# Summing the two expert outputs of a token: fewer additions on TensorE, a second load queue, and matmuls ahead

### What is the reference?

```python
# layer 0                                         # layer 1: the same sum with grouped top-2
top_vals, top_idx = jax.lax.top_k(gate_logits, 2)
top_w = jax.nn.softmax(top_vals, axis=-1)
for e in range(E):
    h = gelu(xf @ w1[e].T)
    out = out + comb_f[:, e:e + 1] * (h @ w2[e].T)
...
t = t + _L0_ffn_ref(_ln_t(t), ...)
x = _from_tokens(t, x)
```

### What was edited?

The groups with X added on TensorE are 2, 5, 8, 11, 14, 17 instead of all odd ones, so VectorE adds X in 12 groups instead of 9. The second choices of groups 2 to 17 are loaded by eight transfers of 256 KB issued by GpSimd, instead of by SyncE between the first choices. TensorE runs 7 matmuls whose results nobody reads (512 columns each) behind the last matmul of the experts.

```diff
+        self.s_got_p = [new(f"{L}_got_p{k}") for k in range(len(GOT) - 2)]
...
     def on_act(self, q):
-        return q % 2 == 1
+        return q % 3 == 2
...
         for k, n in enumerate(GOT):
-            for c in range(2):
-                sp.dma_start(self.got[:, q:q + n, c, :], ys[:, q:q + n, c, :]).then_inc(self.s_got[k], 16)
+            sp.dma_start(self.got[:, q:q + n, 0, :], ys[:, q:q + n, 0, :]).then_inc(self.s_got[k], 16)
+            if k < 2:
+                sp.dma_start(self.got[:, q:q + n, 1, :], ys[:, q:q + n, 1, :]).then_inc(self.s_got[k], 16)
             q += n
...
+    def gpsimd(self, pool):
+        ys = self.m["ys"][0:2 * TOK, :].rearrange("(s q p) d -> p q s d", s=2, p=P)
+        q = sum(GOT[0:2])
+        for k, n in enumerate(GOT[2:]):
+            pool.dma_start(self.got[:, q:q + n, 1, :], ys[:, q:q + n, 1, :]).then_inc(self.s_got_p[k], 16)
+            q += n
+
     def scalar(self, act):
...
-                act.wait_ge(self.s_got[arrives[g]], 32)
+                k = arrives[g]
+                act.wait_ge(self.s_got[k], 32 if k < 2 else 16)
+                if k >= 2:
+                    act.wait_ge(self.s_got_p[k - 2], 16)
...
     def tensor(self, pe):
         nc, sem, ident = self.nc, self.sem, self.m["ident"]
+        keep_warm(nc, self.m, 7)
...
             for s, count in stored:
                 pool.wait_ge(s, count)
+            combine.gpsimd(pool)
```

### What did one profiled run look like?

How to read it: one execution, slowest core, us unless ns; L and a number is a source line. 1 busy time by engine, 2 the same in 40 slices (tenths; PEclk the granted TensorE clock), 3 DMA queues, 4 the chain that set the end, 5 groups by cost and what they waited for, 6 DMA issues and landing times. The chain is left out here.

```text
span 1712.3 us, 27025 instructions
## 1 busy us (share of the span) xinstructions
PE 1434.0 (84%) x8026; PEld 976.3 (57%) x8027; DVE 1203.3 (70%) x1158; ACT 942.8 (55%) x1847; POOL 1194.5 (70%) x778
## 2 busy tenths in 40 slices
PE   7777777787667999999978777787787578999996
PEld 4333333333244999999965333333333255999995
DVE  5999999999966222222238999999999955444443
ACT  6888888888833111111138888888888722111012
POOL 3999999999963344444316999999999922555540
PEclk9999999999978999999988999999999978999998
DMA  6777778777838011111146778778877563111115
GB/s 180 173 176 173 159 170 176 166 162 174 179 117 350 29 37 37 37 37 37 28 151 147 163 171 176 165 162 177 176 157 170 124 250 118 50 46 46 49 43 178
DMA packets 73433, 227.59 MB, mean 133 GB/s; under 512 B 12080, under 2 KB 23728, under 8 KB 63920
## 3 DMA queue, kind: packets, MB, share of 16 engines
q1 hardware_dynamic: 63856, 199.81, 47.5%
q0 software_dynamic: 9536, 27.27, 4.9%
HBM read 188.04 MB, written 38.99 MB: 133 GB/s over the span
## 5 line engine op out<-in xcount | busy, mean ns | idle before, releaser
L650 DVE TENSOR_TENSOR_SCAN L_h<-ps,L_h 128x770 f32<-128x770 f32 x384 | 658.7, 1748 | 25.9 <-ACT ps L528 25.1
L747 POOL TENSOR_TENSOR L_h<-L_h,L_cbq 128x1536 f32<-128x1536 f32 x192 | 607.9, 3179 | 11.5 <-DVE L_h L650 11.5
L528 ACT ACTIVATE ps<-L_dwq,L_negA 128x384 f32<-128x384 f32 x768 | 413.1, 573 | 121.8 <-DVE L_h L650 117.8
L757 POOL TENSOR_TENSOR L_h<-L_dwq,L_cbq 128x1152 f32<-128x1152 f32 x96 | 292.3, 3045 | 19.6 <-DMA L_cbq<-cb_rows 19.6
L367 PE MATMUL ps<-L_h,same 128*32 128x384 f32 x1536 | 187.0, 512 | 73.9 <-POOL L_h L747 73.9
L1409 ACT ACTIVATE L0e_hT<-ps 128x512 f32<-128x512 f32 x86 | 51.4, 597 | 265.1 <-PE ps L1374 265.1
L1427 DVE COPY Xn<-L_w 128x2048 f32 x86 | 107.9, 1256 | 118.7 <-PE ps L1374 107.3
L637 DVE TENSOR_TENSOR L_h<-L_dwq,ps 128x1536 f32<-128x1536 f32 x96 | 166.1, 1731 | 4.6 <-DMA L_dwq<-dw_rows 4.5
L1374 PEld LDWEIGHTS ps<-L0e_xT,Xn 128*128 128x128 f32 x1376 | 157.0, 192 | 2.1 <-DVE L0e_xT L1420 1.0
L1374 PEld LDWEIGHTS ps<-L1e_xT,Xn 128*128 128x128 f32 x1376 | 156.5, 192 | 2.6 <-DVE L1e_xT L1420 1.0
L1374 PE MATMUL ps<-L1e_xT,Xn 128*128 128x128 f32 x1376 | 157.3, 275 | 0.8 <-DVE L1e_xT L1420 0.8
(11 more groups left out here) (280 smaller groups left out, 2144.6 us busy)
## 6 DMA issues: line engine op xcount, KB each, us to landing
L_dwq<-dw_rows SPq DMA_DIRECT2D x192, 384.0 KB, 6.4
L_cbq<-cb_rows SPq DMA_DIRECT2D x192, 288.0 KB, 10.7
dw_rows<-L_dw SPq DMA_DIRECT2D x48, 384.0 KB, 2.3
L_w<-in_up SPq DMA_DIRECT2D x16, 1024.0 KB, 11.9
L_w<-in_down SPq DMA_DIRECT2D x8, 1024.0 KB, 32.7
L_w<-results SPq DMA_DIRECT2D x32, 256.0 KB, 5.6
L_w<-in_down SPq DMA_DIRECT2D x8, 512.0 KB, 27.8
tok_rows<-Xn POOLq DMA_DIRECT2D x4, 768.0 KB, 11.5
```

The source lines that it names most:

```text
L528: nc.scalar.activation(da(c), dwq[:, r, c % Q, 0, :], ACT.Exp, scale=negA[:, 0, c:c + 1]).then_inc(sem["da"], 1)
L650: nc.vector.tensor_tensor_scan(h_pair(r, j), da_pair(j), h_pair(r, j), 0.0, ALU.mult, ALU.add).then_inc(sem["scan"], 1)
L747: nc.gpsimd.tensor_tensor(hc[:, Q * k:Q * k + Q, :], driven(r, k), spread(cbq[:, r, k, :]), ALU.mult).then_inc(sem["hc"], 1)
L757: nc.gpsimd.tensor_tensor(driven(r, k)[:, g:Q], dwq[:, r, g:Q, 1, :], cbq[:, r, Q + 3 - k, :].unsqueeze(1).to_broadcast([P, Q - g, T]), AL ...
```

### What were the times without the change?

| what | layer 0 | layer 1 |
|---|---|---|
| last matmul of the experts ends (us) | 866.67 | 1682.86 |
| first load of the sum is issued | 870.47 | 1686.64 |
| ScalarE scales group 0, group 2 | 873.03, 875.83 | 1689.25, 1692.53 |
| TensorE's first matmul of the sum | 874.12 | 1690.34 |
| ScalarE copies group 17, the last, to X | 891.40 | 1707.54 |
| one scatter by GpSimd, 128 rows of 1 KB (on the engine) | 1.00 | 0.99 |

### Faster or slower?

The kernel needs nearly the same time, 0.36% more.

The changed kernel takes 1719.99 us, median of 12 runs (1714.70 to 1722.73), against 1713.19 us before (12 runs beside it). The ratio is 1.0036, with a 95% interval of 1.0026 to 1.0046: it is slower, by 4 to 8 us. The profiled execution took 1719.45 us with a span of 1717.7.

The account below looks back on a forecast made before the run. A loop through all engines was taken to set the pace in two stretches of the 1712.3 us span; five 2.55 us loops ended at 890.9 (891.40 before) and 1707.2 (1707.54), about 1 us gained: 1711 us, range 1707.5 to 1714.

Parts of the forecast that it names:

- The step that the queue adds little: Loads of both sums: DMA share is already 0.88, GpSimd's transfers compete with groups 0 to 2, group 2 no earlier.
- The step that a loop with X added in each turn takes 2.55 us for three groups: Loop through all engines in both sums: 0.85 us a group against 0.815 before, so it gets no shorter.
- The step that ScalarE copies group 2 some 2.3 us after scaling it: Start of each sum: copy near 878.1 and 1694.4; five loops then put the last copy at 890.9 and 1707.2.
- The step that the idle matmuls gain about 1 us: Before each sum: they cover most of TensorE's 7.5 us idle, early groups run at full clock; about 1 us gained overall.
- The slow way that was named: GpSimd's eight transfers take 31 us, each sum ends 12 us later, time 1736 us; chance of slower 0.03.
- The forecast of a change within 0.5%: Whole kernel: 1711 us predicted, range 1707.5 to 1714; chance 0.95 within 0.5%, 0.02 faster, 0.03 slower.

### Why was the prediction wrong?

Two parts of the change each lose time, and their losses overlap. The main cause of the slowdown is the second load queue. Loading the second choices through GpSimd, with nothing else changed, made the kernel 1.0034 times as long (1.0021 to 1.0048), as much as the whole change did (1.0036). In every kernel with that queue the sum ends 23.3 to 25.9 us behind its first load, in every kernel without it 20.7 to 22.9. The 16 DMA engines were busy already and moved hardly more bytes than before (3.35 MB against 3.28 in 10 us); the queue only changed whose bytes came first. A 256 KB load of first choices landed after 10.4 us instead of 5.6, while second choices ran ahead.

The queue is not the whole cause. The new choice of groups, alone, made the kernel 1.0027 times as long (1.0018 to 1.0036), and the change with all loads back on SyncE was still at 1.0032 (1.0021 to 1.0044). So either part is enough for most of the loss.

- **The step that the queue adds little, since the DMA share is already 0.88 there.** This is the one that failed. That no bandwidth was to be gained was right. But the competition of the two queues, which the forecast named, was put at nothing, and the queue alone made the kernel 1.0034 times as long. A group needs a row of each stream, so the later of its two loads sets the time. Group 4 was ready 7.9 us behind the first load before and 10.25 after, in layer 0; in layer 1 group 1 already came 3.55 us later.
- **The step that a loop with X added in each turn takes 2.55 us for three groups, 0.85 us a group against 0.815.** Right: 2.53 to 2.54 us after the change. What was underrated is where it begins (the next step). With the new choice of groups alone the two sums ended 1.15 and 1.62 us later, and the kernel took 1.0027 times as long, 3.1 to 6.2 us.
- **The step that ScalarE copies group 2 some 2.3 us after scaling it, near 7.7 us behind the first load.** This one failed as well, whatever the queue did. In ScalarE's program the copy stands behind the scaling of group 4, and had the forecast followed that order, the row of group 4 before (878.35, 7.9 us behind the first load) would have put the copy past 8.3 us. It was measured at 9.4 and 8.9 us with the new choice of groups alone, and at 10.7 and 11.6 after the whole change. Five loops of 2.53 us behind that give 21.6 to 24.3 us, not 20.5; in layer 0 after the change the first two loops ran partly at 1.2 GHz besides (3.63 and 3.14 us).
- **The step that the idle matmuls gain about 1 us, since the early groups run at full clock.** Not borne out: alone they gave 1.0003 (0.9992 to 1.0014). The early groups wait for loads, not for TensorE. In layer 1 the spell at 1.2 GHz, which before had ended some 9.4 us behind the first load, came later and lay 6 to 13 us behind it. In layer 0 the sum ran at full clock throughout and ended 0.2 us earlier, and the next block's first shift came 0.7 us later than before.
- **The slow way that was named: eight GpSimd transfers at the pace of 768 KB in 11.5 us, so 12 us lost in each sum.** The place was right, the mechanism was not: GpSimd's loads landed after a median of 7.6 us, sooner than SyncE's. What was late were the other queue's loads, and the loss was 4.1 and 3.4 us in the two sums.
- **The forecast of a change within 0.5%.** Right in size, not in sign. The time moved by 0.36%, and the range of 1707.5 to 1714 us held neither part's loss: the queue alone took 1720.35 us, the new choice of groups alone 1716.87.

The parts do not add. The queue alone cost 1.0034 and the new groups alone 1.0027, both with the idle matmuls 1.0036, and taking either one out of the change did not bring the time back (1.0032 without the queue, 1.0047 with the old groups). Both without the idle matmuls were not run. While loads are late, the longer loop is hidden behind them, which fits; but with X added on TensorE for every second group again, layer 0's sum ended 1.7 us earlier than with the whole change and layer 1's 0.2 us later, so how far that goes stays open. Part of the new groups' loss stays open too: of the 3.1 to 6.2 us, 2.8 lie in the two sums.

### What carries over to other kernels?

Here the DMA engines were already busy, and a second queue brought no bandwidth (335 GB/s against 328); it gave away the order of arrival. In such a case put streams that are consumed in pairs on one queue in the order of use, and read from the trace which transfer the first step of each loop stands behind, in program order, before counting what a loop costs per turn. Idle matmuls ahead of a stage that waits for loads gave nothing here (1.0003): in layer 1 the low clock only came later.

### What was not expected of the hardware?

With GpSimd's transfers of 256 KB held back until they were nearly needed, the median one landed after 4.3 us, sooner than the 7.6 us of the whole change. But the slowest took 9.3 us, issued when SyncE's queue was busy (82.7% of the engines' time from 876 to 886), and the sum waited for it. So the late queue was SyncE's in the whole change and GpSimd's there; what sets the share of one against the other was not settled.

A second spell at the low clock came after layer 0's sum, at the start of the next block. After the change (windows, columns as above):

```profile
890.00:893.70 3.70, 3.31 (x20) 2.77 (x20) 2.57 (x7) 1.02 (x3) 0.00 (x0) 1.00 0.00 0
893.70:895.50 1.80, 0.00 (x0) 0.00 (x0) 0.00 (x0) 0.37 (x1) 0.00 (x0) 1.00 0.00 0
895.50:899.00 3.50, 3.43 (x8) 1.97 (x8) 1.26 (x2) 2.17 (x6) 1.57 (x2) 0.55 0.01 2
899.00:901.00 2.00, 2.00 (x6) 1.27 (x5) 1.94 (x11) 0.00 (x0) 0.92 (x1) 0.50 0.00 0
```

and before:

```profile
888.00:891.40 3.40, 3.35 (x21) 2.77 (x20) 2.31 (x6) 1.55 (x5) 0.00 (x0) 1.00 0.35 147
891.40:893.00 1.60, 0.00 (x0) 0.00 (x0) 0.00 (x0) 0.37 (x1) 0.00 (x0) 1.00 0.00 0
893.00:896.00 3.00, 2.30 (x8) 1.27 (x8) 1.47 (x3) 2.05 (x6) 1.95 (x3) 1.00 0.03 8
```

TensorE was busy for 3.3 of 3.7 us up to the copy, then idle for 1.8 us, and ran at 0.50 to 0.55 from the next block's first matmuls, which cost 1.85 us (7.79 us from them to the first shift, 5.94 before). Before, the same pause of 1.8 us (891.36 to 893.18) was followed by 1.00. The spell came, in one trace each, in the kernels with idle matmuls, with the second queue, or with both (6.83 to 7.79 us), and not with the new groups alone (5.94) or with the queue held back (5.95).

The Trainium skill, "TensorE: Matmul & The Clock Gate", section "What's actually happening", says that the clock follows recent activity by periods that run on their own, not from the kernel's start, so that the moment of a change varies. The traces fit that, as the same pause led to either level, but none here shows which of the two it will be.
